# Two heads of a unit on two row halves of TensorE, in a decoder's cross attention

**Profiler page.** The page is one execution under the profiler, slowest core; times in us unless marked ns, Lnnn a source line. Parts: engine busy times, 40 slices in busy tenths (PEclk is TensorE's granted clock), DMA queues, the critical chain, the costliest instruction groups (busy, mean ns, idle before and its releaser), DMA issues.

```text
span 2023.7 us, 60680 instructions
## 1 busy us (share of the span) xinstructions
PE 1843.2 (91%) x23936; PEld 1296.5 (64%) x23936; DVE 1320.9 (65%) x2536; ACT 1124.4 (56%) x1521; POOL 879.8 (43%) x357
## 2 busy tenths in 40 slices
PE   6968899999999999986898876999999999999988
PEld 4735677777777777763343535777777777777764
DVE  4754677777777777773234444777777777777752
ACT  2125566666666666662333234666666666666653
POOL 4154355555555555510000343555555555565500
PEclk8878899999999999997799968999999999999999
DMA  2046566666666666640000056666666666666620
GB/s 82 0 80 123 119 133 140 126 132 130 129 129 140 129 129 133 129 101 1 0 0 30 5 109 119 128 135 130 130 140 129 126 133 127 127 134 139 116 44 18
DMA packets 78663, 207.75 MB, mean 103 GB/s; under 512 B 34568, under 2 KB 37520, under 8 KB 72208
## 3 DMA queue, kind: packets, MB, share of 16 engines
q1 hardware_dynamic: 78608, 206.97, 50.7%
HBM read 54.35 MB, written 0.92 MB: 27 GB/s over the span
## 4 chain that ended last, share of the span: by engine, by line
PE 77%; ACT 6%; issue 5%; SPq 4%; DVE 4%; DMA 2%; POOL 2%; ACTq 0%; POOLq 0%; DVEq 0%; PEldq 0%
PE pw L501 15%; PE ps L470 14%; PE ps L483 13%; PE pw L446 8%; PE pw L450 7%; PE pw L628 3%; PE ps L640 3%; SPq L279 2%; ACT v L746 2%; PE pw L493 2%; ACT outs L781 2%; PE pw L511 1%; PE ps L377 1%; ACT pT L764 1%; DVE pT L893 1%
## 5 line engine op out<-in xcount | busy, mean ns | idle before, releaser
L983 DVE TENSOR_REDUCE bankmax<-ps 112x1 f32<-112x1000 f32 (+1 forms) x1024 | 914.0, 934 | 404.5 <-PE ps L470 368.3
L764 ACT ACTIVATE pT<-ps 128x1344 f32<-128x1344 f32 x512 | 660.9, 1291 | 344.7 <-PE ps L483 344.3
L470 PE MATMUL ps<-kstack,qstack 96*112 96x500 bf16 x1536 | 433.3, 390 | 34.4 <-DVE bankmax L983 33.9
L483 PEld LDWEIGHTS ps<-qstack,kstack 99*128 99x128 bf16 x6144 | 349.2, 98 | 174.8 <-ACT pT L764 75.1
L483 PE MATMUL ps<-qstack,kstack 99*128 99x112 bf16 x6144 | 390.8, 214 | 11.0 <-ACT pT L764 10.0
L501 PE MATMUL pw<-pT,v 128*32 128x112 f32 x12288 | 352.6, 264 | 2.8 <-ACT pT L764 2.8
L501 PEld LDWEIGHTS pw<-pT,v 128*32 128x32 f32 x12288 | 291.0, 111 | 27.1 <-ACT pT L764 3.1
L1143 POOL TENSOR_TENSOR kroom<-kT,w_zero 128x1500 bf16<-128x1500 f32 x64 | 171.9, 2685 | 292.8 <-DMA kstack<-kroom 257.4
L1130 POOL TENSOR_TENSOR qstack<-qall,w_mask 96x896 bf16<-96x896 f32 (+1 forms) x64 | 107.3, 1676 | 396.5 <-PE ps L483 378.6
L470 PEld LDWEIGHTS ps<-kstack,qstack 96*112 96x112 bf16 x1536 | 169.6, 132 | 139.4 <-DVE bankmax L983 57.9
L450 PE MATMUL pw<-w_c_wv,ctx_room 128*128 128x128 f32 x1536 | 222.2, 288 | 10.3 <-ACT v L746 3.6
(11 more groups left out here) (166 smaller groups left out, 1358.9 us busy)
## 6 DMA issues: line engine op xcount, KB each, us to landing
kstack<-kroom SPq DMA_DIRECT2D x1536, 46.9 KB, 2.6
ctx_room<-ctxT_dram SPq DMA_DIRECT2D x64, 750.0 KB, 5.8
kstack<-kstack SPq DMA_DIRECT2D x128, 375.0 KB, 3.8
kstack<-kstack SPq DMA_DIRECT2D x128, 187.5 KB, 3.7
qall<-cT SPq DMA_DIRECT2D x48, 42.0 KB, 3.1
qall<-qall SPq DMA_DIRECT2D x6, 336.0 KB, 9.6
kroom<-m_w_dram SPq DMA_DIRECT2D x1, 1024.0 KB
ctx_room<-m_w_dram SPq DMA_DIRECT2D x1, 1024.0 KB
```

Source lines behind the costliest of these rows:

```text
L470: r = mm(scores[0:UW, j, :KCW], qstack[h][0:SR, g, :, :], kstack[0:SR, h, g, j * KCW:(j + 1) * KCW], start=True, stop=True)
L483: r = mm(turned_scores[0:KW, kt // TPC, kt % TPC * UW:(kt % TPC + 1) * UW], kstack[:, h, g, AT[kt]:AT[kt] + KW], qstack[h][:, g, :, :], st ...
L764: nc.scalar.activation(pT[:, :, g * UW:(g + 1) * UW].rearrange("p (j t) q -> p j t q", j=KC), turned_scores[0:KW, :, :TPC * UW].rearrange( ...
L983: V.tensor_reduce(bankmax[:, k16:k16 + 1, j], scores[0:UW, 2 * j:2 + j, :KCW], AX.XY, ALU.max).then_inc(S["max_done"], 1)
```

**Timings so far.**

| | before |
|---|---|
| median of three runs | 2018.32 us |
| the profiled execution's own time | 2025.54 us |
| its span in the trace | 2023.7 us |
| TensorE matmuls busy | 1843.2 us (91%) |
| weight loads busy | 1296.5 us (64%) |
| VectorE / ScalarE / GpSimd busy | 65% / 56% / 43% |
| granted TensorE clock, 150 to 900 us | 0.98 |
| chain that ended last | TensorE 77%, ScalarE 6%, issue 5% |
| transfers into kstack | 1536 of 46.9 KB, 128 of 375 KB, 128 of 187.5 KB |

**Task.**

```python
def _L0_xattn_ref(query, key, value, Wq, bq, Wk, bk, Wv, bv, Wo, bo):   # layer 1: scale 8 ** -0.5
    q = (query @ Wq.T + bq).reshape(B, Lq, 16, 8).transpose(0, 2, 1, 3)
    k = (key @ Wk.T + bk).reshape(B, Lk, 16, 8).transpose(0, 2, 1, 3)
    v = (value @ Wv.T + bv).reshape(B, Lk, 16, 8).transpose(0, 2, 1, 3)
    energy = jnp.einsum('bhqd,bhkd->bhqk', q, k) / jnp.sqrt(jnp.float32(128))
    attn = jax.nn.softmax(energy, axis=-1)
    out = jnp.einsum('bhqk,bhkd->bhqd', attn, v)
    return out.transpose(0, 2, 1, 3).reshape(B, Lq, 128) @ Wo.T + bo
```

**Patch.** Before, both heads of a unit share each block of 16 rows, and a mask puts zeros in the other head's columns, so all 112 columns pass over 99 rows. After it, head 0 of a unit has rows 0 to 63 of the stack and head 1 rows 64 to 127: eight slots for each of the 8 dimensions, six for the products and two spare, of which three rows of a head carry the maximum. Each turned tile becomes two matmuls of 64 rows and 56 columns, one on each row half; the two halves work in different banks, with one wait that keeps them apart in the middle bank. The scores have 128 rows in place of 96. The columns of the query and key weights are reordered on the host, so that a transfer places one part of four units at once: 768 transfers into kstack in place of 1792. The maxima are turned by eight small matmuls a pair instead of two and copied by four ScalarE copies instead of one. In slot 6 ScalarE copies the sums ahead of the exponential instead of behind it.

```diff
@@ -45,11 +45,12 @@
 K_PARTS = (0, 1, 2, 0, 1, 0)
 Q_PARTS = (0, 0, 0, 1, 1, 2)
-Q_FIRST, Q_AGAIN = (0, 3, 5), ((1, 0), (2, 0), (4, 3))
 Q_STEPS = 4 * CHUNKS
 STACK = len(K_PARTS)
-K_MOVES = HALF + 2
-SR = STACK * UD
+K_USES = [K_PARTS.count(i) for i in range(3)]
+SLOTS = 8
+SPARE = SLOTS - STACK
+HR = HD * SLOTS
 MR = 3
@@ -111,9 +115,9 @@
         w["m_w2"] = ctx_room[:, :E * EH].rearrange("p (e f d) -> p e f d", e=E, f=2)
         w["f_w1"] = kroom[:, :FH]
         w["f_w2"] = kroom[:, FH:2 * FH].rearrange("p (f d) -> p f d", d=D)
-        kstack = sb("kstack", SR + MR, 2, UNITS, KEYS, dtype=BF16)
-        qall = sb("qall", SR, UNITS, ROWS, dtype=BF16)
-        qstack = [sb(f"qstack{p}", SR + MR, UNITS, 2, N, dtype=BF16) for p in range(2)]
+        kstack = sb("kstack", D, 2, UNITS, KEYS, dtype=BF16)
+        qall = sb("qall", D, UNITS, ROWS, dtype=BF16)
+        qstack = [sb(f"qstack{p}", D, UNITS, 2, N, dtype=BF16) for p in range(2)]
         ident16 = sb("ident16", UW, UW, dtype=BF16)
         v = [sb(f"v{p}", KW, KT, UNITS, VW) for p in range(2)]
@@ -126,7 +130,7 @@
         num = sb("num", D, 2, N)
         bias_out = sb("bias_out", D, 1)
         turned = sb("pT", D, KT * UNITS * UW)
-        pT = turned[0:KW, :].rearrange("p (t q) -> p t q", t=KT)
+        pT = turned[0:KW, :].rearrange("p (u s t q) -> p u s t q", u=UNITS, s=2, t=KT)
         used = [0]
@@ -173,7 +177,7 @@
         pw = ctx.enter_context(nc.psum_tensor("pw", [D, 2, 512], F32))
         scores, turned_scores = ps
         pv_sums = pw[:, 0, :2 * UW].rearrange("p (r q) -> p r q", r=2)
-        max_rows = pw[SR:SR + MR, 0, 2 * UW:4 * UW].rearrange("p (u q) -> p u q", u=2)
+        max_rows = pw[:, 0, 2 * UW:3 * UW].rearrange("p (u q) -> p u q", u=2)
         piece_bank = pw[:, 1, :]
         den_bank = pw[:, 1, :UW].rearrange("p (r q) -> p r q", r=2)
@@ -213,6 +217,14 @@
             eng.wait_ge(S[group], 16 * len(weights_of[group]))
+        def keys_placed(eng, half, i, elements):
+            eng.wait_ge(S[f"k_placed{half}{i}"], elements * (16 * K_USES[i]))
+        def slot_rows(r):
+            return slice(SPARE + r, D, SLOTS)
         block = ctx.enter_context(nc.Block())
             def load_ctx(p, at):
                 sp.dma_start(ctx_t[p], d["ctxT"][at, :, :]).then_inc(S[f"ctx_in{p}"], 16)
-            def rows_of(r):
-                return slice(r * UD, (r + 1) * UD)
             def stack_keys(b, bp, half):
-                units = slice(half * HALF, (half + 1) * HALF)
-                def place(r, signal):
-                    for u in range(half * HALF, (half + 1) * HALF):
-                        sp.dma_start(kstack[rows_of(r), bp, u, :], kpart[K_PARTS[r]][rows_of(u), :]).then_inc(S[signal], 16)
-                def again(r, at, blocks=1):
-                    to, origin = (slice(i * UD, (i + blocks) * UD) for i in (r, at))
-                    sp.dma_start(kstack[to, bp, units, :], kstack[origin, bp, units, :]).then_inc(S[f"k_stack{half}"], 16)
+                def place(i):
+                    of_half = slice(half * D // 2, (half + 1) * D // 2)
+                    for r in range(STACK):
+                        if K_PARTS[r] == i:
+                            sp.dma_start(kstack[slot_rows(r), bp, half * HALF:(half + 1) * HALF, :], kpart[i][of_half, :]
+                                         ).then_inc(S[f"k_placed{half}{i}"], 16)
                 sp.wait_ge(S["k_split"], 3 * b + 1)
-                place(0, f"k_first{half}0")
+                place(0)
                 sp.wait_ge(S["k_split"], 3 * b + 3)
-                place(1, f"k_first{half}1")
-                sp.wait_ge(S[f"k_first{half}0"], 16 * HALF * (b + 1))
-                again(5, 0)
+                place(1)
                 sp.wait_ge(S["k_parts"], b + 1)
-                place(2, f"k_stack{half}")
-                sp.wait_ge(S[f"k_first{half}1"], 16 * HALF * (b + 1))
-                again(3, 0, 2)
+                place(2)
             def stack_queries(layer, i):
@@ -300,14 +304,11 @@
                     sp.wait_ge(S["q_step"], Q_STEPS * layer + CHUNKS + 3 + (CHUNKS - 1) * (2 * i + 1))
                 else:
                     sp.wait_ge(S["q_parts"], CHUNKS * (layer + 1))
-                r = Q_FIRST[i]
-                if i == 2:
-                    sp.wait_ge(S["q_first"], 16 * UNITS * (len(Q_FIRST) * layer + 2))
-                    for to, at in Q_AGAIN:
-                        sp.dma_start(qall[rows_of(to), :, rows], qall[rows_of(at), :, rows]).then_inc(S["q_all"], 16)
-                for u in range(UNITS):
-                    sp.dma_start(qall[rows_of(r), u, rows], qpart[Q_PARTS[r]][rows_of(u), rows]).then_inc(S["q_first"], 16)
+                if i == 0 and not layer:
+                    sp.wait_ge(S["q_zero"], 1)
+                for r in range(STACK):
+                    if Q_PARTS[r] == i:
+                        sp.dma_start(qall[slot_rows(r), :, rows], qpart[i][:, rows]).then_inc(S["q_first"], 16)
             def cross(layer):
@@ -467,7 +468,7 @@
                         if j != 1 and n is not None:
                             pe.wait_ge(S["max_done"], 2 * n - 1 + j // 2)
-                        r = mm(scores[0:UW, j, :KCW], qstack[h][0:SR, g, :, :], kstack[0:SR, h, g, j * KCW:(j + 1) * KCW],
+                        r = mm(scores[0:UW, j, :KCW], qstack[h][:, g, :, :], kstack[:, h, g, j * KCW:(j + 1) * KCW],
                                start=True, stop=True)
                         if j:
                             r.then_inc(S["s_ready"], 1)
@@ -479,9 +480,17 @@
                         pe.wait_ge(S["exp_done"], n)
                     if g % 2 == 0:
                         pe.wait_ge(S["rows_done"], pair + 1)
-                    for kt in range(KT):
-                        r = mm(turned_scores[0:KW, kt // TPC, kt % TPC * UW:(kt % TPC + 1) * UW],
-                               kstack[:, h, g, AT[kt]:AT[kt] + KW], qstack[h][:, g, :, :], start=True, stop=True)
+                    for i in range(KT):
+                        for s in range(2):
+                            kt = TURN_ORDER[s][i]
+                            if i == TPC * 2 and s == 1:
+                                pe.wait_ge(S["middle_left"], n + 1)
+                            rows, (bank_at, at) = slice(s * HR, (s + 1) * HR), divmod(s * KT + kt, SLOTS)
+                            r = mm(turned_scores[0:KW, bank_at, at * N:(at + 1) * N], kstack[rows, h, g, AT[kt]:AT[kt] + KW],
+                                   qstack[h][rows, g, s, :], start=True, stop=True)
+                            if i == TPC - 1 and s == 0:
+                                r.then_inc(S["middle_left"], 1)
                     r.then_inc(S["st_ready"], 1)
                 def turn_max(pair, i, first=False):
@@ -490,7 +499,11 @@
                     if not first:
                         pe.wait_ge(S["rows_done"], pair)
                     for u in range(2):
-                        r = mm(max_rows[:, u, :], mpart[:, 2 * i + u, :], ident16[:], start=True, stop=True)
+                        for s in range(2):
+                            of_head = ident16[:, s * N:(s + 1) * N]
+                            mm(max_rows[s * HR:s * HR + 2, u, :], mpart[:, 2 * i + u, 0:2], of_head, start=True, stop=True)
+                            r = mm(max_rows[s * HR + HR // 2:s * HR + HR // 2 + 1, u, :], mpart[:, 2 * i + u, 2:3], of_head,
+                                   start=True, stop=True)
                     r.then_inc(S["rows_ready"], 1)
                 def weigh_values(hp, r, half):
@@ -498,7 +511,7 @@
                     for kt in range(half * KT // 2, (half + 1) * KT // 2):
                         for c in range(4):
                             u = 4 * r + c
-                            m = mm(pv_sums[VW * c:VW * (c + 1), r, :], v[hp][:, kt, u, :], pT[:, kt, u * UW:(u + 1) * UW],
+                            m = mm(pv_sums[VW * c:VW * (c + 1), r, :], v[hp][:, kt, u, :], pT[:, u, :, kt, :],
                                    start=(kt == 0), stop=(kt == KT - 1))
                     if half and r:
                         m.then_inc(S["pv_ready"], 1)
@@ -761,16 +775,17 @@
                     g = k16 % UNITS
                     act.wait_ge(S["st_ready"], n + 1)
-                    nc.scalar.activation(pT[:, :, g * UW:(g + 1) * UW].rearrange("p (j t) q -> p j t q", j=KC),
-                                         turned_scores[0:KW, :, :TPC * UW].rearrange("p j (t q) -> p j t q", t=TPC),
-                                         ACT.Exp).then_inc(S["exp_done"], 1)
+                    nc.scalar.activation(pT[:, g].rearrange("p s t q -> p (s t q)").rearrange("p (j c) -> p j c", j=KC),
+                                         turned_scores[0:KW, :, :SLOTS * N], ACT.Exp).then_inc(S["exp_done"], 1)
                 def copy_rows(pair, k16):
                     h, g = divmod(k16, UNITS)
                     act.wait_ge(S["rows_ready"], pair + 1)
```

(69 more changed lines are left out.)

**Effect.** Slower: a run takes 11.1% more time than it did.

The changed kernel takes 2243.44 us (median of four runs, 2238.28 to 2250.07) against 2017.41 us (four runs): ratio 1.1111, 95% interval 1.1077 to 1.1145. The prediction was 1970 us, between 1915 and 2085.

The account below looks back on a forecast made before the run. The prediction took the chain of waits in the two cross-attention stages to lie mostly on TensorE. Its terms summed as 2018 - 128 + 96 + 13 - 19 - 10 = 1970 us, between 1915 and 2085.

Parts of the forecast that it names:

- twelve pairs on the row halves go at about 30 ns, 0.36 us in all: Turned scores of each cross-attention slot: overlapping halves take 0.36 us instead of 0.61, 128 us off the path.
- a change of tiling costs 0.13 us, twelve more times in a pass, 1.5 us: TensorE changes tiling twice more in a slot, at 0.13 us a change: 96 us added in all.
- the four small copies of the maxima take about 1 us and hold up slot 6 by 0.2 us: ScalarE's copies of the maxima, hidden except in slot 6: 0.2 us a pass, 13 us added.
- the sums copied first save 0.3 us a pass: Sums copied first free the turning of the maxima from its wait: 0.3 us a pass, 19 us less.
- fewer key transfers shorten each stage's start by 5 us: Start of each cross-attention stage: fewer key transfers save an estimated 5 us each, 10 us in the sum.
- The strongest way to the slower side: Turned scores: halves don't overlap, 0.65 us, no gain, tiling changes still paid, about 2115 us; slower overall had chance 0.30.

Follow-up runs that it names:

- a loop of 1778 records: The changed kernel with row halves in the turned scores of every even element alone, whole-row matmuls for the odd ones: 2188.63 us, ratio 1.0833.
- one of about 1586: The changed kernel with each turned tile again one matmul of all 128 rows and 112 columns: median 2061.93 us, ratio 1.0104.

**Why the prediction was wrong.**

**The main cause was in no term of the sum: the length of TensorE's loop.** The change raises its records in one turn from 1484 to 1970, and TensorE then has to fetch the loop's instructions anew in every turn: 100 instruction packets between 300 and 900 us instead of 5, and a gap of 2.84 to 3.52 us behind each of the 26 jumps back, where before there was none, and more gaps later in the turn. The gaps over 1.5 us come to 180.8 us, 79.2 us of it right behind the jumps, and 23 of those 26 begin within 0.15 us of the start of an instruction packet. The prediction counted the extra matmuls by their time alone and put nothing down for the room that their instructions take. Two runs show it from both sides. The kernel before, with nothing but its turned matmuls cut in two (1868 records), took 2242.96 us, ratio 1.1084, as slow as the change with its 2243.44 us, ratio 1.1111. The whole change with TensorE's loop written out, so that nothing jumps back, took 2034.68 us, ratio 1.0048. The Trainium skill, "Runtime: NRT & Kernel Launch", section "Instruction fetch mechanics", says that a taken branch to a page that the engine no longer holds forces a fetch before it goes on; the 3.20 us gap at the loop's start agrees. The same section puts 2048 instructions in TensorE's memory. Here a loop of 1778 records was fetched in every turn and one of about 1586 in some, so the measured edge, in records of the trace, lies lower.

**The clock added to it.** Behind the gaps the granted clock fell: to 0.50, 1.2 GHz, between 561.3 and 564.6 us, right behind a gap of 3.20 us, and to a mean of 0.95 and 0.91 in 600 us windows of the two stages (the cross attention of layers 0 and 1), where it was 1.00. Between the changed kernel as it is and with its loop written out, which have the same matmuls, 200.8 us of span are 61.0 us of longer matmuls and about 140 us of idle time.

**That twelve pairs on the row halves go at about 30 ns, 0.36 us in all: right in the pace, wrong in the whole.** The halves do work side by side. In the written-out kernel the two matmuls of a pair start 3 ns apart and pairs follow each other every 26 ns, while over all rows a single matmul of 56 columns takes those 26 ns and one of 112 columns 49. Yet the 24 matmuls take 0.54 us. Of this 0.31 us is the twelve pairs, about 0.10 us the entry to the halves, and about 0.10 us a standstill in front of the eighteenth matmul. There the program waits until the other half has left the middle bank, a wait that the change brought and that was in no term of the sum: 0.10 x 8 x 64, an estimated 51 us. No run took this wait out alone. Over all rows, in single file, the 24 take 0.62 us, and the twelve whole ones took 0.59 to 0.61, so 0.05 to 0.07 us of the expected 0.25 is left in a slot.

**That a change of tiling costs 0.13 us, twelve more times in a pass, 1.5 us: about right.** The matmuls behind the turned scores pay on leaving the halves: three scores take 0.77 us there, where they took 0.64. Five of the eight slots pay it, an estimate from that price; in the other three the value weighting follows, and its first matmul ends no later than before. The entry costs about 0.10 us in all eight: the first matmul on the halves ends 129 ns behind the one before it, and over all rows 26 ns. Eight times 0.10 and five times 0.13 us make an estimated 1.5 us a pass. The Trainium skill, "TensorEngine Tiling (Array Packing)", section "Key Properties", says that a change of tiling mode drains TensorE; by the 0.77 and 0.64 us, and the 129 and 26 ns, the trace agrees that a change has a price.

**What the row halves gave in sum.** By these terms the faster pairs (0.28 us a slot, 2.2 us a pass) are eaten up by the changes of tiling and the wait in the middle bank. The passes come out a little better. With whole rows in the turned scores again and all else of the change kept, an undisturbed pass took 23.7 us, and with the halves in the written-out kernel 23.3 us, the time of before. So the halves gave about 0.35 us a pass, and the rest of the change cost as much; which part of it did was not tried alone.

**That the four small copies of the maxima take about 1 us and hold up slot 6 by 0.2 us: right in kind, too small.** They take 1.00 us. TensorE waited for them 28.1 us in 58 waits in the changed kernel and 34.5 us in 70 in the written-out one, about 0.5 us each, where 13 us in all was expected. ScalarE's share of the chain in the written-out kernel is 13%, where it was 6%.

**That the sums copied first save 0.3 us a pass: not seen alone.** The copy does run ahead of the exponential, and TensorE's wait for it (32.1 us in 68 waits before) is gone, but the longer wait for the four copies ahead of it probably takes what it frees: an undisturbed pass of the written-out kernel, 23.3 us, is no shorter than before. It wasn't tried by itself.

**That fewer key transfers shorten each stage's start by 5 us: right in direction, too small.** The stage's first pass took 39.4 us in both stages and takes 23.3 and 27.5 us. A gap of 13 to 14 us in it is gone (the kernel before with its turned matmuls cut in two, which has the old transfers, kept 13.4 and 10.9 us of it), and the DMA-issuing queue's 4% of the chain is 0%. This is why the written-out kernel stays near the old time although 13 gaps are left in it.

**The strongest way to the slower side, halves in single file at 0.65 us, named the wrong mechanism.** The halves overlap, and even single file would cost only 0.62 us a slot against 0.59 to 0.61 before. With the same 24 matmuls over all rows the kernel took 2267.19 us, with the same 298 instruction packets as the change: there too the time was lost in gaps of fetching.

**What to carry to other kernels.**

Before splitting matmuls inside a hardware loop, count TensorE's instructions in one turn (a matmul is two: its weight load and itself) and look at the instruction queue's packets in a window of the loop. If they are near none before and many after, the loop has outgrown the engine: write it out, or make its body shorter, before judging the change itself. A gap with the releaser "issue" in the midst of equal matmuls is the sign, and each such gap may also cost clock.

A mean hides waits. Here 24 matmuls in 0.54 us look as if the halves hardly overlapped, and the starts of the single matmuls show pairs at 26 ns with two pauses of about 0.10 us, one ahead of them and one in their midst. So look at single starts before calling an overlap absent, and count a semaphore wait that TensorE has on itself as a term of its own.

**What the runs showed that was not expected.**

- A loop of 1484 records fetched nothing, one of about 1586 fetched in one stage and not in the other of its one trace (2031.56 to 2108.26 us over its runs), and 1778, 1868 and 1970 fetched about nine or ten packets in every turn. Why the two stages of the 1586 differ stays open; that the loop's place against the 16 KB pieces matters was not tried.
- Fetching is not slow in itself. The written-out loop fetched 93 packets in the window of 300 to 900 us, as many as the looped ones, and had 13 gaps of over 1.5 us instead of 65. What makes the 13 stays open.
- The price doesn't follow the number of records closely: 1778 cost 8%, 1868 (in the old layout) and 1970 both 11%.
- In the changed kernel stage 1 lost more than stage 0 with the same loop (147 us against 80, 42 gaps against 23, among them a further one about 5 us behind the jump). What sets their number was not found.
